# Scores and maxima of attention tiles 1 and 2 in two halves, ahead of the turned scores of tiles 0 and 1

## Chip, cores and metric

The kernel runs on the 8 cores of one Trainium2 chip, each core with 16 of 128 batches and no exchange between cores. The metric is the device time of the slowest core in microseconds (us); lower is better.

## What is computed

Three attention blocks and a feed-forward block, in sequence, on 64 tokens of 128 features per batch, 16 heads of 8 features:

```python
# L0: x attends to ctx; relu on q, k, v; a mask over query rows; no output projection
q, k, v = relu(x @ Wq + bq), relu(ctx @ Wk + bk), relu(ctx @ Wv + bv)
scores = where(mask, q @ k.T / sqrt(128 // 16), 1e-9)
x = layernorm(softmax(scores) @ v + x) * gamma + beta
# L1 self attention of x, then cross attention of x to ctx
x = layernorm(x + mha(x, x)) * ln1_g + ln1_b
x = layernorm(x + mha(x, ctx)) * ln2_g + ln2_b
x = layernorm(x + relu(x @ ff_w1 + ff_b1) @ ff_w2 + ff_b2) * ln3_g + ln3_b
```

## The kernel before

A core's 1024 tokens are 8 tiles of 128 rows (two batches each). Each of the three attention layers handles the 8 tiles, so there are 24 numbered attention tiles, `Tile(0)` to `Tile(23)`, and a feed-forward stage of 8 steps at the end that overlaps the last of them. The five engines each have a program of their own, in an order written out by hand; semaphores tie them together, and every engine works strictly in the order of its program.

For one attention tile g the work is this:

- TensorE projects keys, queries and values (`project_keys`, `project_queries`, `project_values`; L469, L486, L501, and L491, L477 and L506 for mask and bias rows). ScalarE copies them out with their bias (`take_keys` L766, `take_queries` L779, `take_values` L787 or `take_values_to_move` L798). GpSimd spreads the keys over the heads (`spread_keys`, L1154, two instructions for a tile, for the two batches), into `Kx`.
- `score(g)` (L520) makes the scores: 8 matmuls of 32 rows by 64 columns of the array, for 4 strips of heads and 2 batches, in the order strip 0 to 3, each strip into a PSUM bank of its own in `score_banks`. There is one set of score banks, so `score(g)` waits for both subtractions of tile g-1.
- VectorE takes the maxima over the keys in one instruction on all four banks (`maxima`, L945), and subtracts them in two halves (`shift`, L953, h = 0 for strips 0 and 1, h = 1 for strips 2 and 3), into `shifted`.
- `turn_scores(g, h)` (L532) transposes one half of the shifted scores, 4 transposes, into `pt_bank`. There is one such bank, so `turn_scores(g, 1)` waits for the exponential of the first half, and `turn_scores(g, 0)` for that of the second half of tile g-1.
- ScalarE takes the exponential of what was turned (`exponentials(g, h)`, L806), from `pt_bank` into `PT`. In its program `exponentials(Tile(0), 0)` stands ahead of the values of tile 1 (L787, 4 instructions), those of tile 2 (L798) and `exponentials(Tile(0), 1)`.
- `weigh_values(g)` (L553) multiplies by the values, `copy_ot` (L817), `turn_back` (L567), `invert` (L965), `normalise` (L976), `attn_residual` (L990) and `moments` (L1000, L1004) make the output and the statistics of the norm, one to three tiles later.

TensorE's program starts with warm-up matmuls and the first tiles one by one, of which the end is

```python
            project_values(Tile(1))
            pe.wait_ge(ident_set, 1)
            turn_scores(Tile(0), 0)
            score(Tile(1))
            project_values(Tile(2))
            turn_scores(Tile(0), 1)
```

and then runs a loop over i from 1, with the projections of tile i+2, `turn_back(i-2)`, `turn_scores(i, 0)`, `score(i+1)`, `weigh_values(i-1)`, `turn_scores(i, 1)`. VectorE's loop is `maxima(i)`, `shift(i, 0)`, `shift(i, 1)`, and then the output and norm of tiles i-2 to i-4.

Of the kernel before, what the change touches and what calls it, by code (L numbers as in the profile page):

```python
# [10 lines left out]
ALU = mybir.AluOpType  # L11
ACT = mybir.ActivationFunctionType
AX = mybir.AxisListType
# [8 lines left out]
G = ATTN * TILES  # L22
PAIRS = H // 2
HALF = H // 2
HP = HALF // 2
VC = DH + 1
STRIPS, OWN = 4, 4
# [8 lines left out]
FCH = FF // P  # L36
USED = (HP - 1) * 32 + 2 * VC
B_V_AT = (2, 3)
# [38 lines left out]
def build(nc, a, out):  # L77
    ctx = ExitStack()
    with ctx:
        def sb(name, shape, dt=F32):  # L80
            return ctx.enter_context(nc.sbuf_tensor(name, shape, dt))
# [4 lines left out]
        def sem(name):  # L86
            return ctx.enter_context(nc.semaphore(name))
# [41 lines left out]
        Vn = sb("Vn", [P, 2, 2, VC, PAIRS])  # L129
        row_max = sb("row_max", [P, 2, 2, HALF])  # L130
        shifted = sb("shifted", [P, 2, 2, HALF, S])
        PT = sb("PT", [P, 2, 2, HP, P])
        OT = sb("OT", [P, 2, 2, P])
# [79 lines left out]
        q_ready = sem("q_ready")  # L213
# [3 lines left out]
        ahead_copied = sem("ahead_copied")  # L217
        k_spread = sem("k_spread")
        scored = sem("scored")
        max_ready = sem("max_ready")  # L220
        shift_ready = [sem("shift_ready0"), sem("shift_ready1")]
        scores_turned = [sem("scores_turned0"), sem("scores_turned1")]
        pt_ready = [sem("pt_ready0"), sem("pt_ready1")]
# [31 lines left out]
        def kv_in(g):  # L255
            if g.tile == 0 and g.layer != SELF:
                return ctx0
            return xcT[:, g.tile, 0 if g.layer == SELF else 1, :]
# [4 lines left out]
        def w_of(g, m):  # L263
            if g.layer:
                return w_kqv[:, g.layer - 1, m, :]
            return [w_k0, w_q0, w_v0[:, :]][m]
# [12 lines left out]
        def v_at(g):  # L279
            if g.n in (1, 2):  # L280
                return (ot_bank if g.n == 1 else tail_bank)[:, 2 * P:3 * P]
            return proj_bank[:, 2 * P:3 * P]

        def laid_at_once(g):

            return AT_ONCE_FROM <= g.n < TILES
# [44 lines left out]
        def scores(h):  # L331

            return score_banks[:, 2 * h:2 * h + 2, 0:OWN * S].rearrange("p r (h k) -> p r h k", k=S)

        def exists(n):
            return 0 <= n < G
# [10 lines left out]
        def wait_spread(engine, n):  # L347

            if n == 0:
                engine.wait_ge(first_spread, 1)  # L350
            else:
                engine.wait_ge(k_spread, n)
# [81 lines left out]
        def _(pe):  # L434
# [61 lines left out]
            def project_values(g):  # L496
                if g.n == 0:
                    pe.wait_ge(w_v0_loaded, 16)
                elif g.n < 3:
                    pe.wait_ge(q_ready, g.n + 1)  # L500
                last = nc.tensor.matmul(v_at(g), kv_in(g), w_of(g, 2), start=not laid_at_once(g),  # L501
                                        stop=g.layer > 0 or laid_at_once(g))
                if g.layer == 0 and not laid_at_once(g):
                    if g.n == 0:
                        pe.wait_ge(b_v_loaded, 16)
                    last = nc.tensor.matmul(v_at(g), ident[:, 0:1].to_broadcast([P, P]), lay_bias[:, :],  # L506
                                            start=False, stop=True)
                last.then_inc(projected, 1)

            def score(g):  # L510

                pe.wait_ge(q_ready, g.n + 1)
                wait_spread(pe, g.n)
                if g.n:
                    pe.wait_ge(shift_ready[0], g.n)
                    pe.wait_ge(shift_ready[1], g.n)
                for r in range(STRIPS):
                    strip = slice(r * STRIP, (r + 1) * STRIP)
                    for b in range(2):
                        last = nc.tensor.matmul(score_banks[b * S:(b + 1) * S, r, 0:OWN * S],  # L520
                                                QT[strip, g.slot, b * S:(b + 1) * S], Kx[strip, g.par, b, :, :],
                                                start=True, stop=True)
                last.then_inc(scored, 1)

            def turn_scores(g, h):
                pe.wait_ge(shift_ready[h], g.n + 1)
                if h == 1:
                    pe.wait_ge(pt_ready[0], g.n + 1)
                elif g.n:
                    pe.wait_ge(pt_ready[1], g.n)  # L530
                for c in range(HP):
                    last = nc.tensor.transpose(pt_bank[:, c * P:(c + 1) * P],  # L532
                                               shifted[:, g.par, h, 2 * c:2 * c + 2, :], ident[:, :])
                last.then_inc(scores_turned[h], 1)

            def weigh_values(g):
# [12 lines left out]
                for h in range(2):  # L549
                    pe.wait_ge(pt_ready[h], g.n + 1)  # L550
                    for b in range(2):
                        for c in range(HP):
                            last = nc.tensor.matmul(  # L553
                                ot_bank[32 * c:32 * c + 2 * VC, h * P + b * S:h * P + (b + 1) * S],
                                Vx[:, g.slot, b, :, :, h * HP + c], PT[:, g.par, h, c, b * S:(b + 1) * S],
                                start=True, stop=True)
# [108 lines left out]
            project_keys(Tile(2))  # L665
            project_queries(Tile(2))
            project_values(Tile(1))
            pe.wait_ge(ident_set, 1)
            turn_scores(Tile(0), 0)
            score(Tile(1))  # L670
            project_values(Tile(2))
            turn_scores(Tile(0), 1)

            for i in range(1, FFN_AT):
                if not exists(i + 3):
                    f_turn(0)
                elif Tile(i + 3).layer:
                    turn_inputs(Tile(i + 3))
                elif i in B_V_AT:
                    project_b_v(B_V_AT.index(i))  # L680
                project_keys(Tile(i + 2))
                project_queries(Tile(i + 2))
                project_values(Tile(i + 2))
                if exists(i - 2):
                    turn_back(Tile(i - 2))
                if i in AHEAD:
                    project_ahead(Tile(AHEAD[i]))
                if exists(i - 3) and Tile(i - 3).layer:
                    project_out(Tile(i - 3))
                turn_scores(Tile(i), 0)  # L690
                score(Tile(i + 1))
                weigh_values(Tile(i - 1))
                if exists(i - 2) and Tile(i - 2).layer:
                    turn_attn(Tile(i - 2))
                turn_scores(Tile(i), 1)
# [243 lines left out]

        @block.vector  # L940
        def _(dve):
            def maxima(g):
                dve.wait_ge(scored, g.n + 1)
                every = score_banks[:, :, 0:OWN * S].rearrange("p r (h k) -> p r h k", k=S)
                nc.vector.tensor_reduce(row_max[:, g.par, :, :].rearrange("p g (r h) -> p (g r) h", h=OWN), every,  # L945
                                        AX.X, ALU.max).then_inc(max_ready, 1)

            def shift(g, h):
                dve.wait_ge(max_ready, g.n + 1)
                if g.n >= 2:  # L950
                    dve.wait_ge(scores_turned[h], g.n - 1)
                top = row_max[:, g.par, h, :].rearrange("p (r h) -> p r h", h=OWN).unsqueeze(3)
                nc.vector.tensor_tensor(shifted[:, g.par, h, :, :].rearrange("p (r h) k -> p r h k", h=OWN), scores(h),  # L953
                                        top.to_broadcast([P, 2, OWN, S]), ALU.subtract).then_inc(shift_ready[h], 1)
# [6 lines left out]
            def invert(g):  # L961
                dve.wait_ge(o_back, g.n + 1)
                if TILES < g.n < G - 1:
                    dve.wait_ge(y_done, Tile(g.n - 1).later() + 1)
                nc.vector.reciprocal(inv_sum[:, g.par, :, :], outputs()[:, :, :, DH]).then_inc(inv_ready, 1)  # L965
# [96 lines left out]
            take_first_keys()  # L1062
            spread_first_keys()
            for i in range(0, G):
                maxima(Tile(i))
                shift(Tile(i), 0)
                shift(Tile(i), 1)
                if exists(i - 2):
                    invert(Tile(i - 2))
                if exists(i - 3):  # L1070
                    attn_residual(Tile(i - 3))
                if exists(i - 2):
                    normalise(Tile(i - 2))
                if exists(i - 3):
                    moments(an, i - 3)
                if exists(i - 4):
                    norm(Tile(i - 4))
                if exists(i - 3):
                    mean(an, i - 3)
# [232 lines left out]
```

## Time and profile before

| | us |
|---|---|
| median of 3 runs | 114.36 |
| the three runs | 113.88, 114.36, 114.37 |
| the profiled execution | 113.9 |
| its span, from first to last instruction, slowest core | 112.0 |
| spans of the 8 cores | 111.4 to 112.0 |
| TensorE matmul busy | 105.8 (95%) |
| VectorE busy | 97.9 (87%) |
| ScalarE busy | 83.2 (74%) |
| GpSimd busy | 82.7 (74%) |

The profile is of core 5. PE is TensorE's matmul row, PEld its weight loads, DVE VectorE, ACT ScalarE, POOL GpSimd. A matmul's record lasts from its start to its modelled end; where matmuls follow each other the next starts before the last has ended, so the distance between two starts tells what a group occupies, and the length of its record tells when its result is there. Float32 matmuls on the full array show as two records each.

### The profile page before, as it was taken

To read this page: it belongs to the slowest core of one execution; us is meant where nothing else is said; L and a number is where in the kernel's file an instruction comes from. 1 tells how busy PE (TensorE), PEld (TensorE's weight loads), DVE (VectorE), ACT (ScalarE), POOL (GpSimd) and SP (SyncE) were. 2 spreads that over 40 slices of the span, in tenths; PEclk is the share of its full clock that TensorE was granted. 3 is DMA by queue.
4 is the path that set the end of the run, shared out by engine and by line. 5 is a ranking of instruction groups with operands and counts; after the bars stand their busy time and mean duration, and the time that the engine had idled before them with its cause. 6 is when DMAs were issued, how large, how long until landed. Compare 5 with 4: busy or idle time off the path is not lost.

```text
span 111.9 us, 4992 instructions; the slowest of 8 cores (111.4 to 112.0 us)
## 1 busy us (share of the span) xinstructions
PE 105.8 (95%) x1792; PEld 88.2 (79%) x1792; DVE 97.9 (87%) x248; ACT 83.2 (74%) x246; POOL 82.7 (74%) x201
## 2 busy tenths in 40 slices
PE   6979999999999999999999999999999999999940
PEld 6857698767987789877897777877779789999930
DVE  5466698999999999999999999999999974979992
ACT  1439856879888898788977788677886867778760
POOL 7018826679898989888988889888898424999850
PEclk9999999999999999999999999999999999999997
DMA  2799313314141151101001111000101000000021
GB/s 59 164 259 265 120 30 96 84 35 116 27 104 35 32 114 26 26 19 29 23 23 23 26 24 31 23 23 20 29 22 26 19 0 6 0 26 23 23 70 47
DMA packets 10255, 6.01 MB, mean 54 GB/s; under 512 B 7404, under 2 KB 9336, under 8 KB 10232
## 3 DMA queue, kind: packets, MB, share of 16 engines
q1 hardware_dynamic: 9936, 5.50, 19.3%
q8 instruction: 14, 0.23, 0.9%
q10 hardware_dynamic: 296, 0.21, 0.6%
q14 instruction: 9, 0.07, 0.3%
HBM read 3.55 MB, written 0.52 MB: 36 GB/s over the span
## 4 chain that ended last, share of the span: by engine, by line
PE 76%; DVE 8%; DMA 5%; POOL 4%; issue 3%; SPq 1%; DVEq 0%; POOLq 0%
PE pt_bank L532 21%; PE score_banks L520 13%; PE ot_bank L553 12%; DMA xcT<-turned 5%; PE proj_bank L501 4%; PE proj_bank L486 4%; PE tail_bank L567 4%; PE ot_bank L578 3%; PE proj_bank L469 3%; PE tail_bank L587 3%; DVE f_scaled L1016 2%; DVE f_stats L1000 2%; PE proj_bank L621 2%; PE proj_bank L441 2%; DVE state L1028 1%
## 5 line engine op out<-in xcount | busy, mean ns | idle before, releaser
L945 DVE TENSOR_REDUCE row_max<-score_banks 128x16 f32<-128x1024 f32 x24 | 29.3, 1222 | 3.8 <-PE score_banks L520 3.4
L953 DVE TENSOR_TENSOR shifted<-score_banks,row_max 128x512 f32<-128x512 f32 x48 | 30.9, 686 | 0.8
L806 ACT ACTIVATE PT<-pt_bank 128x512 f32<-128x512 f32 x48 | 29.1, 607 | 1.3 <-PE pt_bank L532 1.1
L532 PE MATMUL pt_bank<-ident,shifted 128*128 128x128 f32 x192 | 29.7, 277 | 0.0
L1154 POOL TENSOR_TENSOR Kx<-KT,own_head 128x256 f32<-128x256 f32 x34 | 20.7, 612 | 9.0 <-ACT KT L766 8.8
L532 PEld LDWEIGHTS pt_bank<-ident,shifted 128*128 128x128 f32 x192 | 21.5, 141 | 1.6 <-DVE shifted L953 0.4
L817 ACT ACTIVATE OT<-ot_bank 128x256 f32<-128x256 f32 x24 | 9.2, 384 | 13.9 <-PE ot_bank L553 13.6
L553 PEld LDWEIGHTS ot_bank<-PT,Vx 128*18 128x18 f32 x768 | 12.0, 114 | 8.8 <-DMA Vx<-Vn 6.9
L520 PE MATMUL score_banks<-Kx,QT 32*64 32x256 f32 x384 | 16.6, 398 | 0.7 <-DVE Kx L1042 0.5
L553 PE MATMUL ot_bank<-PT,Vx 128*18 128x64 f32 x768 | 15.8, 223 | 0.0
L1164 POOL TENSOR_TENSOR a_rstd<-a_var_eps,neg_half 128x1 f32<-128x1 f32 x24 | 13.6, 568 | 2.0
L1186 POOL TENSOR_TENSOR x_bias<-a_scaled,wide_rows 128x128 f32<-128x128 f32 x24 | 10.9, 455 | 1.9
L1161 POOL TENSOR_SCALAR a_var_eps<-a_mean_var 128x1 f32<-128x1 f32 x24 | 5.3, 222 | 8.4 <-DVE a_mean_var L1004 7.7
L1181 POOL TENSOR_TENSOR a_scaled<-state,wide_rows 128x128 f32<-128x128 f32 x24 | 10.9, 456 | 0.0
L520 PEld LDWEIGHTS score_banks<-Kx,QT 32*64 32x64 f32 x384 | 6.1, 129 | 5.0 <-ACT QT L779 4.2
L831 ACT ACTIVATE state<-a_z,a_shift,a_rstd 128x128 f32<-128x128 f32 x18 | 8.9, 496 | 0.0
L567 PE MATMUL tail_bank<-ident,OT 114*128 114x114 f32 x48 | 8.6, 261 | 0.0
L639 PE MATMUL score_banks<-w,hidT 128*128 128x128 f32 x64 | 8.3, 275 | 0.0
L965 DVE RECIPROCAL inv_sum<-tail_bank 128x16 f32<-128x16 f32 x24 | 6.0, 252 | 2.4 <-PE tail_bank L587 2.4
L779 ACT ACTIVATE QT<-proj_bank,with_w_k 128x128 f32<-128x128 f32 x21 | 7.8, 370 | 0.0
L639 PEld LDWEIGHTS score_banks<-w,hidT 128*128 128x128 f32 x64 | 7.7, 192 | 0.0
L750 ACT ACTIVATE xcT<-proj_bank,with_w_k 128x128 f32<-128x128 f32 x16 | 7.6, 473 | 0.0
(147 smaller groups left out, 221.6 us busy)
## 6 DMA issues: line engine op xcount, KB each, us to landing
Vx<-Vn SPq DMA_DIRECT2D x88, 18.0 KB, 1.8
wide_rows<-wide SPq DMA_DIRECT2D x1, 704.0 KB, 9.3
xcT<-turned SPq DMA_DIRECT2D x1, 512.0 KB, 8.1
state<-x SPq DMA_DIRECT2D x2, 256.0 KB, 5.6
w<-weights SPq DMA_DIRECT2D x2, 256.0 KB, 3.5
out<-state SPq DMA_DIRECT2D x8, 64.0 KB, 1.5
w_kqv<-weights SPq DMA_DIRECT2D x2, 192.0 KB, 2.7
xcT<-turned SPq DMA_DIRECT2D x1, 256.0 KB, 6.0
```

Of the source, the lines that this page charges most:

```text
L520: last = nc.tensor.matmul(score_banks[b * S:(b + 1) * S, r, 0:OWN * S], QT[strip, g.slot, b * S:(b + 1) * S], Kx[strip, g.par, b, :, :], s ...
L532: last = nc.tensor.transpose(pt_bank[:, c * P:(c + 1) * P], shifted[:, g.par, h, 2 * c:2 * c + 2, :], ident[:, :])
L553: last = nc.tensor.matmul(ot_bank[32 * c:32 * c + 2 * VC, h * P + b * S:h * P + (b + 1) * S], Vx[:, g.slot, b, :, :, h * HP + c], PT[:, g. ...
L567: last = nc.tensor.transpose(tail_bank[:, h * P:h * P + USED], OT[0:USED, g.par, h, :], ident[0:USED, 0:USED])
L639: last = nc.tensor.matmul(f_y(f), hidT[:, f % 2, c, :], w_2[:, c, :], start=(c == 0), stop=(c == FCH - 1))
L806: nc.scalar.activation(PT[:, g.par, h, :, :].rearrange("p c q -> p (c q)"), pt_bank[:, :], ACT.Exp, scale=SCALE).then_inc(pt_ready[h], 1)
L945: nc.vector.tensor_reduce(row_max[:, g.par, :, :].rearrange("p g (r h) -> p (g r) h", h=OWN), every, AX.X, ALU.max).then_inc(max_ready, 1)
L953: nc.vector.tensor_tensor(shifted[:, g.par, h, :, :].rearrange("p (r h) k -> p r h k", h=OWN), scores(h), top.to_broadcast([P, 2, OWN, S]) ...
L1154: last = nc.gpsimd.tensor_tensor(Kx[:, g.par, b, :, :], keys, own, ALU.mult)
L1164: nc.gpsimd.tensor_tensor(t.rstd[:, slot:slot + 1], t.var_eps[:, slot:slot + 1], neg_half[:, :], ALU.pow)\
L1181: nc.gpsimd.tensor_tensor(an.scaled[:, g.par, :], state[:, g.tile, :], wide[:, R_G + g.layer, :], ALU.mult)\
L1186: nc.gpsimd.tensor_tensor(x_bias[:, g.tile, :], an.scaled[:, g.par, :], wide[:, R_OUT + g.layer, :], ALU.add)\
```

## The change

Three things change, all for tiles 1 and 2 alone. `score` waits for the first subtraction of the tile before, makes strips 0 and 1, then waits for the second one and makes strips 2 and 3. `maxima` becomes two instructions of half the size, the first of which waits for strips 0 and 1 alone. And TensorE's order is turned round: `score(Tile(1))` now stands ahead of `turn_scores(Tile(0), 0)`, and `score(Tile(2))` ahead of `turn_scores(Tile(1), 0)`. The programs of ScalarE, GpSimd and SyncE stay as they are.

```diff
+            def score_strips(g, strips):
+                for r in strips:
...
+                return last
+
             def score(g):

                 pe.wait_ge(q_ready, g.n + 1)
                 wait_spread(pe, g.n)
+                if g.n in IN_HALVES:
+                    pe.wait_ge(shift_ready[0], g.n)
+                    score_strips(g, (0, 1)).then_inc(half_scored, 1)
+                    pe.wait_ge(shift_ready[1], g.n)
+                    score_strips(g, (2, 3)).then_inc(scored, 1)
+                else:
+                    if g.n:
+                        pe.wait_ge(shift_ready[0], g.n)
+                        pe.wait_ge(shift_ready[1], g.n)
+                    score_strips(g, range(STRIPS)).then_inc(scored, 1)
...
             project_values(Tile(1))
+            score(Tile(1))
             pe.wait_ge(ident_set, 1)
             turn_scores(Tile(0), 0)
-            score(Tile(1))
             project_values(Tile(2))
             turn_scores(Tile(0), 1)
...
-                turn_scores(Tile(i), 0)
-                score(Tile(i + 1))
+                if i + 1 in IN_HALVES:
+                    score(Tile(i + 1))
+                    turn_scores(Tile(i), 0)
+                else:
+                    turn_scores(Tile(i), 0)
+                    score(Tile(i + 1))
...
+            def maxima_of_half(g, h):
+                if h == 0:
+                    dve.wait_ge(half_scored, IN_HALVES.index(g.n) + 1)
+                else:
+                    dve.wait_ge(scored, g.n + 1)
+                nc.vector.tensor_reduce(row_max[:, g.par, h, :].rearrange("p (r h) -> p r h", h=OWN), scores(h),
+                                        AX.X, ALU.max).then_inc(half_max_ready, 1)
...
             for i in range(0, G):
-                maxima(Tile(i))
+                if i in IN_HALVES:
+                    maxima_of_half(Tile(i), 0)
+                    maxima_of_half(Tile(i), 1)
+                else:
+                    maxima(Tile(i))
```

TensorE before, from the turned scores of tile 0 to the second turned half of tile 1 (L532 turned scores, L520 scores, L553 weighed values, the rest projections):

```order
L532 MATMUL pt_bank<-ident,shifted 128x128 x4
L520 MATMUL score_banks<-Kx,QT 64x256 x8
L501 MATMUL tail_bank<-w_v,xcT 128x128
L506 MATMUL tail_bank<-lay_bias,ident 128x128
L532 MATMUL pt_bank<-ident,shifted 128x128 x4
...
L532 MATMUL pt_bank<-ident,shifted 128x128 x4
L520 MATMUL score_banks<-Kx,QT 64x256 x8
L553 MATMUL ot_bank<-PT,Vx 18x64 x16
L532 MATMUL pt_bank<-ident,shifted 128x128 x4
```

And the same place now (L544 turned scores, L517 scores, L565 weighed values):

```order
L517 MATMUL score_banks<-Kx,QT 64x256 x8
L544 MATMUL pt_bank<-ident,shifted 128x128 x4
L504 MATMUL tail_bank<-w_v,xcT 128x128
L509 MATMUL tail_bank<-lay_bias,ident 128x128
L544 MATMUL pt_bank<-ident,shifted 128x128 x4
...
L517 MATMUL score_banks<-Kx,QT 64x256 x8
L544 MATMUL pt_bank<-ident,shifted 128x128 x4
L565 MATMUL ot_bank<-PT,Vx 18x64 x16
L544 MATMUL pt_bank<-ident,shifted 128x128 x4
```

Both times the scores no longer stand between the two turned halves of one tile; two projection matmuls are left there at tile 0, and the weighed values of tile 0 at tile 1.

VectorE now, for tiles 1 and 2, with the semaphores each waits for (L963 half a maximum, L980 a subtraction):

```order
L963 TENSOR_REDUCE row_max<-score_banks 128x8 [waits half_scored]
L963 TENSOR_REDUCE row_max<-score_banks 128x8 [waits scored]
L980 TENSOR_TENSOR shifted<-score_banks,row_max 128x512 [waits half_max_ready] x2
L963 TENSOR_REDUCE row_max<-score_banks 128x8 [waits half_scored]
L963 TENSOR_REDUCE row_max<-score_banks 128x8 [waits scored]
L980 TENSOR_TENSOR shifted<-score_banks,row_max 128x512 [waits scores_turned0,half_max_ready]
```

Before there was one maximum of 128x16 in place of each pair, waiting for `scored`.

## Rows read from the trace of the kernel before

**Rows 1.** The page's chain of work that ended last, share by engine.
```profile
PE 76%; DVE 8%; DMA 5%; POOL 4%; issue 3%; SPq 1%; DVEq 0%; POOLq 0%
```

**Rows 2.** Timeline of VectorE, tiles 0 to 2: start, length, engine, line, operation.
```profile
8.36 1.29 DVE L953 TENSOR_TENSOR shifted<-score_banks,row_max 128x512 f32<-128x512 f32 x2
10.58 1.23 DVE L945 TENSOR_REDUCE row_max<-score_banks 128x16 f32<-128x1024 f32 x1 [0.93 <-PE score_banks L520]
...
14.06 1.23 DVE L945 TENSOR_REDUCE row_max<-score_banks 128x16 f32<-128x1024 f32 x1 [0.93 <-PE score_banks L520]
```

**Rows 3.** Timeline of VectorE in tiles 4 and 5, and at tile 11.
```profile
21.01 1.23 DVE L945 TENSOR_REDUCE row_max<-score_banks 128x16 f32<-128x1024 f32 x1
...
24.49 1.23 DVE L945 TENSOR_REDUCE row_max<-score_banks 128x16 f32<-128x1024 f32 x1
...
45.46 1.23 DVE L945 TENSOR_REDUCE row_max<-score_banks 128x16 f32<-128x1024 f32 x1
```

**Rows 4.** Timeline of TensorE's matmuls, turned scores of tile 0 to scores of tile 3.
```profile
9.19 0.63 PE L532 MATMUL pt_bank<-ident,shifted 128*128 128x128 f32 x4
9.79 0.69 PE L520 MATMUL score_banks<-Kx,QT 32*64 32x256 f32 x16
10.41 0.49 PE L501 MATMUL tail_bank<-w_v,xcT 128*128 128x128 f32 x2
10.74 0.39 PE L506 MATMUL tail_bank<-lay_bias,ident 128*128 128x128 f32 x2
10.96 0.60 PE L532 MATMUL pt_bank<-ident,shifted 128*128 128x128 f32 x4
11.40 0.39 PE L469 MATMUL proj_bank<-xcT,with_w_k 128*128 128x128 f32 x2
...
12.18 0.39 PE L506 MATMUL proj_bank<-lay_bias,ident 128*128 128x128 f32 x2
12.58 0.66 PE L532 MATMUL pt_bank<-ident,shifted 128*128 128x128 f32 x4
...
14.48 0.66 PE L532 MATMUL pt_bank<-ident,shifted 128*128 128x128 f32 x4
...
16.18 0.60 PE L532 MATMUL pt_bank<-ident,shifted 128*128 128x128 f32 x4
...
16.75 0.69 PE L520 MATMUL score_banks<-Kx,QT 32*64 32x256 f32 x16
```

**Rows 5.** Timeline of GpSimd: the keys of tile 1 spread over the heads.
```profile
8.25 1.18 POOL L1154 TENSOR_TENSOR Kx<-KT,own_head 128x256 f32<-128x256 f32 x2 [5.13 <-ACT KT L766]
```

**Rows 6.** Timeline of TensorE in two short windows within the scores of tile 2.
```profile
13.27 0.48 PE L520 MATMUL score_banks<-Kx,QT 32*64 32x256 f32 x8
...
13.51 0.45 PE L520 MATMUL score_banks<-Kx,QT 32*64 32x256 f32 x8
```

**Rows 7.** Timeline of TensorE and ScalarE at tile 23, where no scores follow.
```profile
90.51 0.60 PE L532 MATMUL pt_bank<-ident,shifted 128*128 128x128 f32 x4
...
91.15 0.61 ACT L806 ACTIVATE PT<-pt_bank 128x512 f32<-128x512 f32 x1 [0.41 <-PE pt_bank L532]
...
91.90 0.30 PE L532 MATMUL pt_bank<-ident,shifted 128*128 128x128 f32 x1
```

**Rows 8.** Timeline of ScalarE, tile 0's exponentials and tile 1's values between them.
```profile
9.95 0.60 ACT L806 ACTIVATE PT<-pt_bank 128x512 f32<-128x512 f32 x1
10.43 1.17 ACT L787 ACTIVATE Vx<-ot_bank 64x64 f32<-64x64 f32 x4
...
11.79 0.59 ACT L806 ACTIVATE PT<-pt_bank 128x512 f32<-128x512 f32 x1
```

**Rows 9.** Timeline of TensorE: turned scores of tile 15, scores of tile 16.
```profile
61.98 0.60 PE L532 MATMUL pt_bank<-ident,shifted 128*128 128x128 f32 x4
62.51 0.69 PE L520 MATMUL score_banks<-Kx,QT 32*64 32x256 f32 x16
```

**Rows 10.** Busy time by stretch: length, then PE, PEld, DVE, ACT, POOL, PEclk, DMA, GB/s.
```profile
4.00:8.00 4.00, 3.09 (x40) 2.41 (x39) 2.16 (x4) 0.63 (x2) 0.00 (x0) 1.00 0.77 204
```

More of the change, by code:

```diff
@@ L24 @@
 HALF = H // 2
+IN_HALVES = (1, 2)
 HP = HALF // 2
@@ L219, in build @@
         scored = sem("scored")
+        half_scored = sem("half_scored")
         max_ready = sem("max_ready")
+        half_max_ready = sem("half_max_ready")
         shift_ready = [sem("shift_ready0"), sem("shift_ready1")]
@@ L508, in project_values @@
                 last.then_inc(projected, 1)
[L510 to L517, printed above, removed]
+            def score_strips(g, strips):
+                for r in strips:
                     strip = slice(r * STRIP, (r + 1) * STRIP)
@@ L522, in score @@
                                                 start=True, stop=True)
-                last.then_inc(scored, 1)
+                return last
+            def score(g):
+                pe.wait_ge(q_ready, g.n + 1)
+                wait_spread(pe, g.n)
+                if g.n in IN_HALVES:
[8 more added lines that the diff above has]
+                    score_strips(g, range(STRIPS)).then_inc(scored, 1)
             def turn_scores(g, h):
@@ L948, in shift @@
             def shift(g, h):
-                dve.wait_ge(max_ready, g.n + 1)
+                if g.n in IN_HALVES:
+                    dve.wait_ge(half_max_ready, 2 * IN_HALVES.index(g.n) + h + 1)
+                else:
+                    dve.wait_ge(max_ready, g.n + 1 - sum(n < g.n for n in IN_HALVES))
                 if g.n >= 2:
@@ L1064, in _ @@
             for i in range(0, G):
-                maxima(Tile(i))
+                if i in IN_HALVES:
+                    maxima_of_half(Tile(i), 0)
+                    maxima_of_half(Tile(i), 1)
+                else:
+                    maxima(Tile(i))
                 shift(Tile(i), 0)
```

## The prediction

> **What bounds the kernel now.** I read four things in turn. The chain of work that ended last [rows 1] puts three quarters of the span on TensorE, so what delays TensorE delays the end, as long as nothing behind it has slack. The timeline of VectorE at the start [rows 2] shows a ring: maxima begin at 10.58 and again at 14.06, 3.48 apart, with 0.93 of idle ahead of each, which ended with the scores of TensorE. In the ring, subtraction follows maximum, the next scores follow the second subtraction, and the next maximum follows the scores. This is the wait that the change goes for. VectorE later [rows 3] has the same step, 24.49 less 21.01, but no idle in front of its maximum: from tile 4 on it is full. Seven steps from 21.01 bring it to 45.46 for tile 11, 3.49 each. So a delay that has reached tile 4 isn't worked off by VectorE. Last I read TensorE around the change [rows 4]: it is itself nearly full. Its turned scores of tile 1 start at 12.58, when it was free at 12.40 (12.18 and 0.22 for the last two projection matmuls), and its scores of tile 3 start 0.57 behind the turned ones (16.18 to 16.75), where 0.53 is what that takes without a wait [rows 9]. The three engines' paths thus lie within a few tenths of each other, and the question is not only what the maxima gain but what the new order makes TensorE wait for.
>
> **Tile 1's scores.** The first half needs the first subtraction (two subtractions end at 8.36 + 1.29 = 9.65, the first of them well before) and the spread keys of tile 1, which GpSimd ends at 8.25 + 1.18 = 9.43 [rows 5]. VectorE's end at 9.65 let the scores start at 9.79 [rows 2, 4], so 0.14 lies between engines; with the same for GpSimd, the first half starts at 9.57, where TensorE is free at about 9.19. The second half starts at 9.79, as all of the scores did.
>
> What does a half cost? Of the 16 records of one tile's scores, 8 start at 13.27 and the other 8 only at 13.51 [rows 6], and the whole group occupies TensorE for 0.62 (9.79 to 10.41 [rows 4]). The eight places of the array (4 strips, 2 batches) seem to run at once, each with two records one behind the other. A half uses four of the places, twice each, as before. So I take the full 0.62 for it, and the second half ends no earlier than the scores did. The other end is half of it, 0.31, by the number of instructions. With 0.31 the second half would start behind the first at 9.88 and be over at 10.19, 0.22 earlier. The Trainium skill, TensorEngine Tiling (Array Packing), Key Properties, says that different tiles of the array can load weights and multiply in parallel; it speaks against this change, as by that rule, which the trace agrees with (two starts of 8 records, 0.24 apart), a half is no shorter than a whole and the sum below is +1.05, where counting instructions would make it +0.83.
>
> **Turned scores of tile 0.** Their first half started at 9.19 and now stands behind the scores, at 10.41. Ahead of other full-array work, the first group behind scores took 0.33 for two records that otherwise take 0.22 (10.41 to 10.74, 10.74 to 10.96 [rows 4]), so add 0.11. Now the step that I think decides: the second turned half waits for the exponential of the first, as there is one bank. Before, scores and projections lay between them, 9.19 to 10.96, and hid it. What the round trip takes bare is seen at tile 23, where no scores follow: turned from 90.51, exponential 91.15 to 91.76, second half 91.90, or 1.39 [rows 7]. The work left between the halves is 0.44 of turning and 0.55 of projections with the 0.11, done at 11.40. So the second half starts at 10.41 + 0.11 + 1.39 = 11.91 instead of 10.96, and TensorE stands still for about 0.5.
>
> **On to tile 2's scores.** From the second turned half to the end of tile 3's projections is 1.44 (10.96 to 12.40): free at 13.35. Going over to the strips costs another 0.09 to 0.10 (0.53 in rows 9, against 0.44 from 10.96 to 11.40 in rows 4), which makes 13.45. Both subtractions of tile 1 are over by then: the first half of its scores is there at 9.57 + 0.69 = 10.26, the maximum starts 0.10 later at 10.36, which is 0.22 ahead of 10.58; the two half maxima are as wide as the two subtractions, 512 each, so I give them the same 1.29, where the whole maximum took 1.23, and all is over at 10.36 + 1.29 + 1.29 = 12.94. That is in time for 13.45 with 0.37 to spare beside the 0.14 between engines; a dearer or cheaper split is hidden, and I cost it at nothing. TensorE decides, and tile 2's scores start 0.18 late against 13.27 in spite of the new order.
>
> **Tile 1's turned scores and tile 3's scores.** They follow at 13.45 + 0.62 = 14.07 in place of 12.58. ScalarE must have taken tile 0's second half by then: its first exponential starts 0.64 behind the turning, at 11.16; from there to the values of tile 1 is 0.48 and to the second exponential 1.36 more [rows 8], 13.00, and it ends at 13.59. In time. The second turned half of tile 1 comes at 14.07 + 0.11 + 1.39 = 15.57 against 14.48, +1.09; the weighed values alone (14.48 less 13.27 less 0.62, so 0.59) are left to hide the wait. From there TensorE's work is as before up to tile 3's scores (2.27, of which 0.04 was idle): 17.80 against 16.75, **+1.05**. VectorE is done with tile 2 at 13.45 + 0.79 + 1.29 + 1.29 = 16.82, before 15.57 + 1.70 = 17.27 (1.70 from 14.48 to 16.18), when its turned scores are due, so what it gained lies idle.
>
> **The rest.** Tile 3 and on are as before, all shifted. VectorE is full from tile 4 [rows 3], so nothing is caught up there. SyncE's and GpSimd's programs are untouched; their work follows the shifted tiles and shifts with them. The sum is 113.9 + 1.05 = 114.95 for the profiled execution; its own time lies 0.46 under the median 114.36, so the median to expect is 114.36 + 1.05, or **115.4**.
>
> Bounds: with a half at 0.31 (-0.22) and no cost for going between full array and strips (-0.32), +0.51. With tile 2's two halves one behind the other (+0.31) and 0.10 for going from turned to weighed values, +1.46. The forecast's own range is thus 114.4 to 115.8.
>
> **Rivals.** *Nearly no change (0.18).* The cheap bounds all hold and TensorE's small idle ahead of later scores, 0.04 at tile 3, takes up a little more at each tile: below +0.5, 114.4 to 114.9. For it: the bounds come from single rows. Against: VectorE's row at 24.49, without idle, which leaves no place for catching up behind tile 4.
>
> *Faster (0.08).* TensorE has 0.18 idle ahead of 12.58, 0.16 ahead of 13.27 and 0.04 ahead of 16.75. With scores in front these could go, and the early maxima keep the ring ahead: 0.38 less, 114.0 on the median. It decides on the round trip from turned half to turned half: it would have to be under 0.9, about what is left between the halves at tile 0, and tile 23 shows 1.39.
>
> *A fall of the clock (0.04).* New idle of some 0.4, 0.5 and 0.4 might bring TensorE from 2.4 to 1.2 GHz for a while. Between 4 and 8 us it is busy only 3.09 of 4.00 and the granted clock stays 1.00, the 2.4 GHz level [rows 10]; 8 to 12 would now look alike. One tile's step of 3.48 at half the clock is up to 3.5 more on top of the loss, about 119.
>
> **Numbers.** Forecast 0.70, and the three rivals 0.18, 0.08 and 0.04. A measurement of this kernel can tell 0.5%, about 0.57, from no change. Of the forecast 0.02 lies under that. Slower: 0.68 + 0.04 = 0.72; same: 0.18 + 0.02 = 0.20; faster: 0.08. The range of 114.3 to 116.0 takes the forecast's own bounds and most of the first rival and leaves out the other two.
>
> **What would show it.** Right: TensorE idle of about 0.5 just ahead of tile 0's second turned half and 0.4 ahead of tile 1's, both ended by ScalarE's exponential; tile 1's half maximum at about 10.4, but scores of tile 2 at 13.4 or later and of tile 3 near 17.8; VectorE idle ahead of tile 3's maximum longer than 0.4, and none from tile 4 on. The halves: second one occupying 0.6. Wrong: tile 3's scores at 16.7 or before, or a delay there that is gone by tile 11.

## The result

| | before | with the change |
|---|---|---|
| median of 22 runs each, us | 114.28 | 115.05 |
| profiled span, slowest core | 112.0 | 113.1 |
| ratio, 95% interval | | 1.0076 (1.0059 to 1.0093) |

The change makes the kernel slower by 0.76%, 0.87 us (0.67 to 1.06). The 115.05 lies in the range of 114.3 to 116.0, on the side that was forecast.

The chain of work that ended last in the profile after, in order of time (start, length, what), through the changed stretch:

```profile
10.70 0.60 PE pt_bank L544 x4
11.30 0.02 issue
11.32 0.61 ACT PT L822
11.93 0.14 issue
12.07 0.63 PE pt_bank L544 x4
...
14.32 0.60 PE pt_bank L544 x4
14.92 0.02 issue
14.94 0.61 ACT PT L822
15.55 0.14 issue
15.69 0.63 PE pt_bank L544 x4
```

Before, the chain went through TensorE's work alone here, but for 0.05. Now ScalarE's exponential stands in the chain twice, once for each tile whose scores were moved. TensorE's timeline, after, says the same in its idle brackets:

```profile
9.12 0.39 PE L509 MATMUL ot_bank<-lay_bias,ident 128*128 128x128 f32 x2
9.84 0.86 PE L517 MATMUL score_banks<-Kx,QT 32*64 32x256 f32 x16 [0.33 <-POOL Kx L1185]
10.63 0.66 PE L544 MATMUL pt_bank<-ident,shifted 128*128 128x128 f32 x4
...
11.35 0.39 PE L509 MATMUL tail_bank<-lay_bias,ident 128*128 128x128 f32 x2
12.07 0.63 PE L544 MATMUL pt_bank<-ident,shifted 128*128 128x128 f32 x4 [0.33 <-ACT PT L822]
...
13.63 0.69 PE L517 MATMUL score_banks<-Kx,QT 32*64 32x256 f32 x16
14.25 0.66 PE L544 MATMUL pt_bank<-ident,shifted 128*128 128x128 f32 x4
14.84 0.66 PE L565 MATMUL ot_bank<-PT,Vx 128*18 128x64 f32 x32
15.69 0.63 PE L544 MATMUL pt_bank<-ident,shifted 128*128 128x128 f32 x4 [0.19 <-ACT PT L822]
...
17.35 0.60 PE L544 MATMUL pt_bank<-ident,shifted 128*128 128x128 f32 x4
17.88 0.69 PE L517 MATMUL score_banks<-Kx,QT 32*64 32x256 f32 x16
```

From first to second turned half takes 1.44 both times (10.63 to 12.07, 14.25 to 15.69), where it took 1.77 with the scores between, and hidden, at tile 0 [rows 4]. The brackets count from the modelled end of the last matmul, so they show less than the whole standstill.

By distances between starts TensorE stands still at three places. A pair of projection matmuls occupies 0.22, so it was free at 9.34 and stood 0.50 until tile 1's scores; it was free again at 11.57 and stood 0.50 until the second turned half of tile 0; and with 0.59 for the weighed values it stood 0.26 (15.43 to 15.69) at tile 1. Before, it stood 0.16 ahead of tile 0's first turned half (8.81 and 0.22, to 9.19), and 0.18, 0.16 and 0.04 at the later places of [rows 4]. The row at 8.81, from the kernel before:

```profile
8.81 0.39 PE L506 MATMUL ot_bank<-lay_bias,ident 128*128 128x128 f32 x2
```

So 1.26 of standing still has taken the place of 0.54. The first of the three is no wait for an exponential: scores need the subtractions and the spread keys, which the new order makes no faster. Tile 1's two halves of the scores start 1.14 and 1.34 after the first subtraction began, against 1.43 for the whole, while the turned half that used to fill that time now comes 1.93 after it instead of 0.83, and the round trip begins only there.

VectorE, after, from tile 0's subtractions to tile 3's maximum, and tile 11's:

```profile
8.70 1.29 DVE L980 TENSOR_TENSOR shifted<-score_banks,row_max 128x512 f32<-128x512 f32 x2
10.56 1.29 DVE L963 TENSOR_REDUCE row_max<-score_banks 128x8 f32<-128x512 f32 x2 [0.58 <-PE score_banks L517]
11.77 1.28 DVE L980 TENSOR_TENSOR shifted<-score_banks,row_max 128x512 f32<-128x512 f32 x2
14.36 1.29 DVE L963 TENSOR_REDUCE row_max<-score_banks 128x8 f32<-128x512 f32 x2 [1.31 <-PE score_banks L517]
...
18.68 1.22 DVE L969 TENSOR_REDUCE row_max<-score_banks 128x16 f32<-128x1024 f32 x1 [0.54 <-PE score_banks L517]
...
46.59 1.23 DVE L969 TENSOR_REDUCE row_max<-score_banks 128x16 f32<-128x1024 f32 x1
```

The maxima did gain at tile 1: 10.56 is 1.86 after tile 0's subtractions began, against 2.22 (8.36 to 10.58 [rows 2]). VectorE then only waits longer for tile 2's scores, 1.31 in place of 0.93. Tile 11's maximum comes 37.89 after tile 0's subtractions, against 37.10 (45.46 less 8.36 [rows 2, 3]): 0.79 late.

Since inputs land at other times on other cores, whole spans differ by a few tenths for reasons of their own. The comparison below starts from tile 0's first subtraction on each core. It gives the median over the 8 cores, in the profiled execution of each kernel, of the distances between first subtractions of two tiles, taken from the start times in the trace:

```
us                    0 to 3   4 to 11  11 to 17  17 to 23  0 to end
before                 10.44    24.44    21.41     21.18    103.68
with the change        11.24    24.44    21.42     21.18    104.47
e1_halves_only         10.34    24.44    21.42     21.19    103.56
e2_order_only          11.36    24.44    21.40     21.18    104.60
e3_first_only          11.25    24.44    21.40     21.18    104.48
e4_second_only         11.17    24.44    21.42     21.19    104.42
e5_cover               10.91    24.44    21.40     21.19    104.13
e6_halves_all          10.08    24.03    21.43     20.72    102.54
e7_maxima_all          10.29    24.28    21.48     20.92    103.28
e8_first_exp_sooner    11.02    24.68    21.40     21.18    104.47
e9_late_place          10.44    25.52    21.41     21.19    104.84
```

The change loses 0.80 by tile 3, and neither a gain nor a loss follows.

### The profile page after: what moved, and what is told of

Read it like the earlier page. It is cut to its first block, busy times and chain, and to the rows that moved or that the text cites. A ratio compares the mean times of both kernels' runs of the same rounds, so it can differ in the third digit from the quotient of the medians.

```text
span 113.1 us, 4992 instructions; the slowest of 8 cores (112.3 to 113.1 us)
## 1 busy us (share of the span) xinstructions
PE 106.8 (94%) x1792; PEld 89.0 (79%) x1792; DVE 97.8 (86%) x250; ACT 83.1 (73%) x246; POOL 82.8 (73%) x201
## 4 chain that ended last, share of the span: by engine, by line
PE 80%; DVE 8%; POOL 4%; issue 4%; ACT 1%; POOLq 0%; DVEq 0%
PE pt_bank L544 21%; PE score_banks L517 14%; PE ot_bank L565 11%; PE proj_bank L504 4%; PE proj_bank L489 4%; PE tail_bank L579 4%; PE score_banks L664 4%; PE ot_bank L590 3%; PE proj_bank L472 3%; PE tail_bank L599 3%; DVE f_scaled L1043 2%; DVE f_stats L1027 2%; PE proj_bank L633 2%; PE proj_bank L444 2%; DVE state L1055 1%
## 5 line engine op out<-in xcount | busy, mean ns | idle before, releaser
L980 DVE TENSOR_TENSOR shifted<-score_banks,row_max 128x512 f32<-128x512 f32 x48 | 30.9, 685 | 0.8
L544 PE MATMUL pt_bank<-ident,shifted 128*128 128x128 f32 x192 | 29.8, 278 | 0.5 <-ACT PT L822 0.5
L969 DVE TENSOR_REDUCE row_max<-score_banks 128x16 f32<-128x1024 f32 x22 | 26.9, 1222 | 2.4 <-PE score_banks L517 2.0
L544 PEld LDWEIGHTS pt_bank<-ident,shifted 128*128 128x128 f32 x192 | 21.4, 141 | 2.9 <-issue 1.6
L565 PEld LDWEIGHTS ot_bank<-PT,Vx 128*18 128x18 f32 x768 | 12.0, 114 | 8.5 <-DMA Vx<-Vn 7.3
L517 PE MATMUL score_banks<-Kx,QT 32*64 32x256 f32 x384 | 17.0, 405 | 0.5 <-POOL Kx L1185 0.3
L565 PE MATMUL ot_bank<-PT,Vx 128*18 128x64 f32 x768 | 15.8, 223 | 0.0
L517 PEld LDWEIGHTS score_banks<-Kx,QT 32*64 32x64 f32 x384 | 6.3, 132 | 4.9 <-ACT QT L795 3.6
```

The lines of the kernel that those rows point to most:

```text
L544: last = nc.tensor.transpose(pt_bank[:, c * P:(c + 1) * P], shifted[:, g.par, h, 2 * c:2 * c + 2, :], ident[:, :])
L565: last = nc.tensor.matmul(ot_bank[32 * c:32 * c + 2 * VC, h * P + b * S:h * P + (b + 1) * S], Vx[:, g.slot, b, :, :, h * HP + c], PT[:, g. ...
```

## The experiments

The theory is that the new order uncovers the round trip turned half, exponential, turned half, through the one bank `pt_bank`, and that the halves as such cost nothing. The main rival is that splitting is what costs: more waits, half scores as long as whole ones, two maxima for one.

**e1_halves_only.** The change with TensorE's order put back.

```diff
-            score(Tile(1))
             pe.wait_ge(ident_set, 1)
             turn_scores(Tile(0), 0)
+            score(Tile(1))
...
-                if i + 1 in IN_HALVES:
+                if i + 1 in ():
```

> Scores and maxima of tiles 1 and 2 in halves, TensorE's order as before. Theory (the loss of the change is the bare round trip turned half, exponential, turned half, which the new order uncovers; the halves themselves cost nothing): no wait of TensorE for an exponential, tile 3's scores about 0.3 us earlier after tile 0's than before, time 0.2 to 0.3 us under the kernel before, ratio 0.997 to 0.999. Rival (the split costs: two waits, two half scores as long as a whole, two maxima for one): slower by most of the 0.87 us of the change, ratio 1.006 to 1.008.

Measured 0.9991 (0.9955 to 1.0027): no difference that the runs can tell, and the rival's 1.006 is out. The trace tells more. Where tile 1's inputs were there in time (core 6), tile 3's scores started 8.13 after tile 0's first subtraction (8.26 to 16.39), against 8.39 before (8.36 to 16.75 [rows 2, 4]), 0.26 earlier, as expected. But in that run core 5 waited for tile 1's inputs, here in TensorE's timeline:

```profile
8.90 0.49 PE L472 MATMUL tail_bank<-xcT,with_w_k 128*128 128x128 f32 x2 [1.10 <-DMA xcT<-turned]
```

and that core set the span of 112.5. So the gain is small beside what the first loads do.

**e2_order_only.** `IN_HALVES = ()`, with TensorE's order of the change kept at both places by `if i + 1 in (1, 2)`: scores and maxima whole.

> TensorE's order as in the change, scores and maxima whole. Theory of the uncovered round trip: as slow as the change or 0.1 us more, since tile 1's scores now wait for the second subtraction too, ratio 1.007 to 1.010, with TensorE idle for an exponential ahead of the second turned halves of tiles 0 and 1. Rival (the split costs): ratio 0.999 to 1.002.

Measured 1.0063 (1.0027 to 1.0098), and 0.92 lost by tile 3. The rival falls here: nothing is split, and the loss is there in full, 0.12 more than in the change. TensorE stands before the second turned halves at 11.73 and 15.34 with the same idle of 0.33 and 0.19 for `PT`, which is ScalarE's exponential.

**e3_first_only** and **e4_second_only.** Both split; only one of the two moves each. e3:

```diff
-                if i + 1 in IN_HALVES:
+                if i + 1 in ():
```

e4:

```diff
-            score(Tile(1))
             pe.wait_ge(ident_set, 1)
             turn_scores(Tile(0), 0)
+            score(Tile(1))
```

> The change with only tile 1's scores ahead of tile 0's turned scores; tile 2's scores behind tile 1's turned ones as before; both split. Theory of the uncovered round trip: one of two waits is left, the one of about 0.5 us at tile 0: time 0.4 to 0.6 us over the kernel before, ratio 1.003 to 1.005. Rival (the two moves are not alike, the loss is all at one place): 1.008 here or 1.000.

> The change with only tile 2's scores ahead of tile 1's turned scores; tile 1's scores behind tile 0's turned ones as before; both split. Theory of the uncovered round trip: the wait at tile 1 alone, whose cover is the weighed values: 0.4 to 0.6 us over the kernel before, ratio 1.003 to 1.005. Rival (the loss is all at tile 0): ratio 0.997 to 1.000 here.

Measured 1.0054 (1.0015 to 1.0094) and 1.0043 (1.0011 to 1.0076). e4 is as expected in size: on core 6, tile 3's scores come 8.89 after tile 0's first subtraction (8.19 to 17.08), 0.50 later than before; its median of 11.17 above holds late inputs too. But the wait at tile 1 is not all of it. Tile 2's scores, moved ahead, start on their first half and then stand for the second subtraction, so that they occupy 1.09 (12.35 to 13.44) in place of 0.62:

```profile
12.35 1.17 PE L517 MATMUL score_banks<-Kx,QT 32*64 32x256 f32 x16
13.44 0.66 PE L544 MATMUL pt_bank<-ident,shifted 128*128 128x128 f32 x4
```

e3 is not as expected: 0.81 lost by tile 3 on nearly all cores, as much as by both moves. Its TensorE shows a wait that I had not counted:

```profile
12.12 0.63 PE L544 MATMUL pt_bank<-ident,shifted 128*128 128x128 f32 x4 [0.33 <-ACT PT L822]
...
13.96 0.63 PE L544 MATMUL pt_bank<-ident,shifted 128*128 128x128 f32 x4 [0.20 <-ACT PT L822]
14.51 0.69 PE L517 MATMUL score_banks<-Kx,QT 32*64 32x256 f32 x16
15.72 0.66 PE L544 MATMUL pt_bank<-ident,shifted 128*128 128x128 f32 x4
```

The turned scores of tile 1 wait at 13.96 for tile 0's second exponential. In ScalarE's timeline of the same kernel that one started only at 13.22, behind values of tile 1 that themselves stood behind the late first exponential:

```profile
11.38 0.60 ACT L822 ACTIVATE PT<-pt_bank 128x512 f32<-128x512 f32 x1 [0.97 <-PE pt_bank L544]
11.87 1.15 ACT L803 ACTIVATE Vx<-ot_bank 64x64 f32<-64x64 f32 x4
13.04 0.28 ACT L814 ACTIVATE Vn<-tail_bank 128x128 f32<-128x128 f32 x1
13.22 0.59 ACT L822 ACTIVATE PT<-pt_bank 128x512 f32<-128x512 f32 x1
```

In the change tile 2's scores fill just this wait, so the second move costs nothing once the first is made. The two losses don't add.

**e5_cover.** The change with other work put into the first round trip.

```diff
             project_values(Tile(2))
+            project_keys(Tile(3))
+            project_queries(Tile(3))
+            project_values(Tile(3))
             turn_scores(Tile(0), 1)
...
-                project_keys(Tile(i + 2))
-                project_queries(Tile(i + 2))
-                project_values(Tile(i + 2))
+                if i > 1:
+                    project_keys(Tile(i + 2))
+                    project_queries(Tile(i + 2))
+                    project_values(Tile(i + 2))
```

> The change, with the projections of tile 3 (keys, queries, values, 1.0 us of TensorE) moved ahead of the second turned half of tile 0, so that they stand in its round trip. Theory of the uncovered round trip: the idle ahead of that half is gone, tile 2's scores start about 0.5 us earlier, but the turned scores of tile 1 then wait about 0.2 us for tile 0's second exponential, and the wait at tile 1 stays: time 0.2 to 0.3 us under the change, ratio to the kernel before 1.004 to 1.006. Rival (the loss has nothing to do with what stands between the turned halves): ratio 1.007 to 1.009 as in the change.

0.33 of the 0.80 came back (10.91 against 11.24), a little more than expected; the ratio of 1.0051 (1.0012 to 1.0090) can't tell it from the change by itself. TensorE's rows:

```profile
12.38 0.60 PE L544 MATMUL pt_bank<-ident,shifted 128*128 128x128 f32 x4
12.91 0.69 PE L517 MATMUL score_banks<-Kx,QT 32*64 32x256 f32 x16
13.76 0.63 PE L544 MATMUL pt_bank<-ident,shifted 128*128 128x128 f32 x4 [0.16 <-ACT PT L826]
15.17 0.63 PE L544 MATMUL pt_bank<-ident,shifted 128*128 128x128 f32 x4 [0.19 <-ACT PT L826]
```

The bracket at tile 0's second turned half is gone, and the next two are what was foretold. The cover could reach only that one place. No run puts other work ahead of the moved scores, where TensorE stands as long (in e5 too, the scores of tile 1 wait 0.33 by their bracket).

**e8_first_exp_sooner.** e3_first_only with a change on ScalarE.

```diff
             exponentials(Tile(0), 0)
             take_values(Tile(1), 0)
+            exponentials(Tile(0), 1)
             take_values(Tile(1), 1)
...
-                exponentials(Tile(i - 1), 1)
+                if i > 1:
+                    exponentials(Tile(i - 1), 1)
```

> Only tile 1's scores moved ahead, as in e3_first_only, and in ScalarE's program the second exponential of tile 0 put between the two batches of tile 1's values, 0.75 us of copies out of its way. e3_first_only lost 0.8 us where I had expected half, and TensorE waited 0.2 us there for this exponential ahead of tile 1's turned scores. Theory (ScalarE's queue behind the late first exponential is the second part of the loss): that wait goes, tile 1's turned scores start 0.3 to 0.5 us earlier after tile 0's first subtraction, tile 3's scores too; ratio to the kernel before 1.003 to 1.006. Rival (the second part is elsewhere on TensorE, the wait only shows it): tile 3's scores as in e3_first_only, 9.20 us after the first subtraction of tile 0, ratio 1.005 to 1.009.

Its six times spread from 115.79 to 118.91, beside a median of 115.34 for the kernel before, and give no ratio; whether the edit has a part in that stays open (see the last section). So the expected ratio is not tested, and the question is answered by the trace alone: on core 4 the turned scores of tile 1 start 1.47 behind tile 0's second half, without a wait, where e3 had 1.84, and tile 3's scores come 8.88 after tile 0's first subtraction, against 9.20.

```profile
11.74 0.63 PE L544 MATMUL pt_bank<-ident,shifted 128*128 128x128 f32 x4 [0.33 <-ACT PT L822]
13.21 0.60 PE L544 MATMUL pt_bank<-ident,shifted 128*128 128x128 f32 x4
```

So 0.3 of e3's loss was ScalarE's queue. The other 0.5 is what the move costs by itself.

**e9_late_place.** The kernel before, with one move at tile 9: `IN_HALVES = ()`, the first place as before, and `if i + 1 in (9,)`.

> The kernel before, whole scores and maxima, with the scores of tile 9 alone moved ahead of tile 8's turned scores. Theory (the round trip of 1.44 us between the turned halves is uncovered wherever the scores leave it, and nothing behind it catches up): TensorE idle ahead of the scores of tile 9, then 0.3 to 0.4 us for the exponential ahead of tile 8's second turned half; 0.7 to 0.9 us later from there to the end, ratio 1.005 to 1.008. Rival (the loss belongs to the start, where ScalarE's values and the ring's wait lie): ratio 0.999 to 1.002.

Measured 1.0059 (1.0018 to 1.0100). From tile 9's first subtraction to tile 10's on core 5 the trace has 4.27 in place of 3.48, +0.79. TensorE on that core:

```profile
36.76 0.40 PE L454 MATMUL ot_bank<-xcT,w_kqv 128*128 128x128 f32 x2
37.56 0.69 PE L517 MATMUL score_banks<-Kx,QT 32*64 32x256 f32 x16 [0.40 <-ACT QT L795]
38.18 0.66 PE L544 MATMUL pt_bank<-ident,shifted 128*128 128x128 f32 x4
38.77 0.66 PE L565 MATMUL ot_bank<-PT,Vx 128*18 128x64 f32 x32
39.62 0.63 PE L544 MATMUL pt_bank<-ident,shifted 128*128 128x128 f32 x4 [0.19 <-ACT PT L822]
```

The round trip is 1.44 again (38.18 to 39.62). Of the standing still, 0.26 is ahead of the second turned half (38.77 and 0.59, to 39.62), and 0.57 ahead of the moved scores (36.76 and 0.23, to 37.56), which wait for tile 8's second subtraction (over at 37.41) and tile 9's queries (37.48). They start 1.44 after tile 8's first subtraction, and in the kernel before it was 1.43: moved ahead, they come no sooner. So what the move costs isn't tied to the start, and the larger part of it here is that the first turned half no longer fills the time of the subtractions.

The rest of the +1.08 between tiles 4 and 11 arose on core 5 ahead of tile 7 and isn't the move's (below).

**e6_halves_all** and **e7_maxima_all.** Since e1 lost nothing, the halves are worth having without the order. e6 is e1 with `IN_HALVES = tuple(range(1, 24))`. e7 is e6 with scores whole, and both half maxima waiting for `scored`:

```diff
             def maxima_of_half(g, h):
-                if h == 0:
-                    dve.wait_ge(half_scored, IN_HALVES.index(g.n) + 1)
-                else:
-                    dve.wait_ge(scored, g.n + 1)
+                dve.wait_ge(scored, g.n + 1)
```

> Scores and maxima in halves for tiles 1 to 23, TensorE's order as before everywhere. Theory (a pair of half maxima lets the first subtraction start 1.21 us behind its start in place of 1.26, and the halves take the idle out of the ring): VectorE's step in tiles 4 to 11 goes from 3.48 to about 3.44, where TensorE's own work is the bound; 0.3 us at the start and up to 0.4 us behind it: 0.4 to 0.8 us under the kernel before, ratio 0.993 to 0.997. Rival (more instructions and waits cost more than they give once every tile has them): ratio 1.000 or more.

> Maxima in halves for tiles 1 to 23, both waiting for the whole scores; scores whole, TensorE's order as before. Theory (VectorE's step is the bound in tiles 4 to 11 and 17 to 22 and the pair is 0.05 us shorter up to the subtraction): 0.2 to 0.5 us under the kernel before, ratio 0.996 to 0.998. Rival (an instruction more is a cost: the pair takes longer than the whole): ratio 1.002 to 1.006.

e7 is 0.9961 (0.9927 to 0.9996), **e6 0.9912 (0.9875 to 0.9948)**: a full 1.0 us under the kernel before, more than I expected, and faster than both kernels of this case. Its table row says where: 0.36 by tile 3, 0.41 between tiles 4 and 11, 0.46 between 17 and 23, nothing between 11 and 17. There TensorE is likely the bound: in e6 it is busy for 20.00 of the 20 us from 40 on, and VectorE for 19.38. VectorE in e6, tiles 7 and 8:

```profile
31.18 1.29 DVE L963 TENSOR_REDUCE row_max<-score_banks 128x8 f32<-128x512 f32 x2
32.38 1.28 DVE L980 TENSOR_TENSOR shifted<-score_banks,row_max 128x512 f32<-128x512 f32 x2
...
34.40 0.18 DVE L1031 BATCH_NORM_AGGREGATE a_mean_var<-a_stats 128x2 f32<-128x6 f32 x1
34.62 0.69 DVE L963 TENSOR_REDUCE row_max<-score_banks 128x8 f32<-128x512 f32 x1
```

The step is 3.44 (31.18 to 34.62), and the 0.04 between the end of the last instruction (34.58) and the next maximum says that VectorE is no longer quite full; TensorE, busy for 20.00 of the 20 us from 20 on (19.97 before), likely sets the pace.

## Why the prediction was right

- **The step that was to decide** did. The bare round trip of 1.39, read at tile 23 [rows 7], plus 0.11 for coming behind scores, was to be 1.50 and is 1.44, twice. e2 shows that the order alone makes the loss, e9 that it does so at another tile, and e5 that work put back between the turned halves gives 0.33 of it back.
- **The three places of idle** were to be about 0.4, 0.5 and 0.4, and are 0.50, 0.50 and 0.26. The prediction named the one ahead of the scores only in passing, by 9.57 against 9.19; it is as large as the one that it called decisive. Of its signs, the 0.4 at tile 1 came out at 0.26, and tile 2's scores came 4.93 after tile 0's first subtraction, not 5.09 (13.45 less 8.36): 0.02 late against before, where 0.18 was forecast.
- **A half of the scores costs as much as a whole.** The second half started at 10.04 and the turned scores at 10.63, 0.59 later; 0.62 was forecast and 0.31 was the other bound. That a half's matmuls run side by side, on places that the other half doesn't use, shows in TensorE's timeline of the change in three short windows, from 9.84 to 9.90, from 10.03 to 10.07 and from 10.30 to 10.35:

```profile
9.84 0.45 PE L517 MATMUL score_banks<-Kx,QT 32*64 32x256 f32 x4 [0.33 <-POOL Kx L1185]
9.84 0.64 PE L517 MATMUL score_banks<-Kx,QT 32*64 32x256 f32 x8 [0.33 <-POOL Kx L1185]
...
10.04 0.66 PE L517 MATMUL score_banks<-Kx,QT 32*64 32x256 f32 x12
```

Four records start at 9.84, one for each place of the first half. Four more start at 10.04, when the second subtraction lets the second half go, while the first four are still in the array.

- **The size was 0.26 too large**, 1.05 against 0.79 on TensorE from tile 0's subtractions to tile 3's scores (9.18 against 8.39). Term by term: turned scores of tile 0 at 1.93 after the first subtraction in place of 2.05, as the second half follows the subtraction's end (9.99) by 0.05 and not by 0.14 and occupies 0.59 and not 0.62 (-0.12); two round trips of 1.44 for 1.50 (-0.12); 1.56 for 1.54 to tile 2's scores (+0.02); 2.19 for 2.23 from the last turned half to tile 3's scores (-0.04). Of the rest of the way from 115.4 to 115.05, 0.08 is the median before, 114.28 in 22 runs against the 114.36 of three. The low end of the forecast's own range was worked out wrongly: +0.51 on the median is 114.9, and 114.4 is +0.51 on the profiled execution's 113.9. The 115.05 lies above both.
- **The split maxima** were costed at nothing because hidden, which held. Their price was wrong in sign: the pair plus start of the subtraction is 1.21, against 1.26 for the whole, a gain of 0.05 where I had put a loss of 0.06. Hidden here, it is what e7 and, it seems, a part of e6 live on.
- **Nothing is caught up** held: 24.44, 21.4 and 21.18 are the same before and after.
- **ScalarE "in time"** held for the change, where the second exponential of tile 0 was over at 13.76, before 14.25. That it makes a second wait for the first move alone, I saw only in e3.

Of the rivals, the nearly unchanged one and the faster one are out by the interval, and the page's granted clock is at 9 tenths or more in every slice after, so there was no fall.

## What to carry to other kernels

When two steps of one engine share a buffer through another engine, the work between them is cover; before moving it away, find the bare round trip somewhere in the trace where no cover stands, and compare it with what is left. Ask too what the moved work itself waits for, and what filled that time before: here that was a wait of 0.50 and at tile 9 of 0.57. A wait that is shortened on one engine gives nothing where the next engine has no slack: VectorE's maximum of tile 1 came 0.36 sooner, and it then waited 0.38 longer for tile 2's scores. And take a change of several parts apart: here the halves alone, everywhere, gain 1.0 us, and the order that came with them loses more than they give at the two tiles.

## What was not expected of the hardware

A pair of 512-wide maxima, independent of each other, is followed by its first subtraction 1.21 after its start, sooner than one 1024-wide maximum (1.26). In the program the first subtraction needs the first maximum alone. Likely the second maximum overlaps the first one's end and gives it time to be read, as 1.29 for a pair of 0.69 each shows an overlap; that was not tried by itself. The Trainium skill, VectorE: DVE Perf Modes, Rules for kernel authors, advises to keep the number of chained operations small. Taken to hold for two maxima that don't depend on each other, it would make e7, with one more instruction a tile, slower; e7's ratio of 0.9961 (0.9927 to 0.9996) goes the other way by little, and the measurement decides.

Loads differ from core to core and from run to run. In e1 one core waited 1.10 for tile 1's inputs while core 6 waited for none. In the run of e8 and e9 ScalarE's copies waited for the value moves, on e8's slowest core by up to 1.08:

```profile
23.11 0.28 ACT L814 ACTIVATE Vn<-proj_bank 128x128 f32<-128x128 f32 x1 [1.08 <-DMA Vx<-Vn]
```

On core 5 of e9 the step from tile 5 to tile 6 is 3.83 in place of 3.57, next to such waits of 0.29 and 0.85, and the kernel before was at 115.34 beside them, too. e3, on another chip, shows the same waits, up to 1.07, on the three of its cores (2, 3 and 6) that lose 0.4 to 0.9 between tiles 4 and 11; the median in the table hides them. Why the moves are slower in some runs stays open.
